# One quarter of a shared expert moved behind the routed experts, and the router's decisions moved to earlier points

## What was changed

TensorE, ScalarE and VectorE run three quarters of the shared expert ahead of the routed tiles and the fourth behind them. The routing steps of VectorE and the rank products of TensorE stand at other places between the blocks, and the two first steps of the cross attention on VectorE (mixing and normalising token tiles 0 and 1) stand between the outputs of the fourth quarter. The loads of context tiles wait for the fourth quarter's last value product, which reads XTA.

```diff
--- before.py
+++ after.py
@@ -318,10 +318,10 @@
                     body(At(LOOP_FROM + 2 * j + u, u, LOOP_FROM // 2 + j, True))
             alone(body, *range(loop_end, end))
 
-        def attention_pair(eng, k, body):
-
-
-            for st in range(-3 if k == 2 else -1, NT - 1):
+        def attention_pair(eng, k, body, first=None):
+
+
+            for st in range((-3 if k == 2 else -1) if first is None else first, NT - 1):
                 body(k, st)
             for i in range(-1, 3):
                 body(k, NT + i)
@@ -416,6 +416,8 @@
                     wait(sp, "v_ps", 0, tf - 1)
                     load_ctx(tf + 2)
                 if k == 2 and live(tf):
+                    if tf == 0:
+                        sp.wait_ge(sh["a_ps"], 16)
                     wait(sp, "cs_ps", 2, tf - 1)
                     sp.dma_start(CXT[:, tf % 2, :, :, :], a["ctxT"][:, one(tf), :, :, :]).then_inc(s["cxt"][tf % 2], 16)
                 if k == 1:
@@ -907,7 +909,7 @@
                 if m == 0:
                     act.preload_act_table(ACT.Gelu)
                     act.wait_ge(s_load[2], 16 * (len(MLP_LOADS) - 1))
-                    for g in range(4):
+                    for g in range(3):
                         shared_group(g, g == 0)
                 else:
                     for st in range(NT + 3, NT + 5):
@@ -918,6 +920,7 @@
                     clear_pads(act, 1, range(1, E1, 2))
                 row_steps(act, MOE[m]["n"], -1, lambda at: expert_step(m, at))
                 if m == 0:
+                    shared_group(3, False)
                     act.preload_act_table(ACT.Exp)
                     act.wait_ge(q["gate"], 1)
                     nc.scalar.activation(gate[:], gate[:], ACT.Exp).then_inc(q["gate_e"], 1)
@@ -1340,7 +1343,6 @@
 
                 q = ms[m]
                 if m == 0:
-                    nc.vector.tensor_tensor(gate[:], tops[:, 1, :], tops[:, 0, :], ALU.subtract).then_inc(q["gate"], 1)
                     dve.wait_ge(q["gate_e"], 1)
                     then(nc.vector.tensor_scalar(gate_1[:], gate[:], 1.0, None, ALU.add))
                     then(nc.vector.reciprocal(wts[:, 0, :], gate_1[:]))
@@ -1366,20 +1368,33 @@
                                                    in1=SG[:, j % 2, :], op0=ALU.add, op1=ALU.mult).then_inc(sh["hid"], 1)
                     if g == 0 and j < 2:
                         take_logits(0, NT - 2 + j)
-                    if g < 2 and j == 0:
-                        route_logits(0, g)
-                        route_first(0, g)
-                    if g < 2 and j == 1:
-                        route_second(0, g)
-                    if g < 2 and j == 2:
-                        route_onehot(0, g)
-                    if g < 2 and j == 3:
-                        route_positions(0, g)
-                    if g == 2 and j == 0:
+                    if (g, j) == (0, 0):
+                        route_logits(0, 0)
+                        route_first(0, 0)
+                    if (g, j) == (0, 1):
+                        route_second(0, 0)
+                        route_onehot(0, 0)
+                    if (g, j) == (0, 3):
+                        route_positions(0, 0)
+                        route_logits(0, 1)
+                        route_first(0, 1)
+                    if (g, j) == (1, 0):
+                        route_second(0, 1)
+                        route_onehot(0, 1)
+                    if (g, j) == (1, 2):
+                        route_positions(0, 1)
+                    if (g, j) == (1, 3):
                         route_table(0)
-                    if g == 2 and j == 1:
+                    if (g, j) == (2, 0):
                         route_packed(0)
+                    if g == 2 and j == 2:
+                        nc.vector.tensor_tensor(gate[:], tops[:, 1, :], tops[:, 0, :], ALU.subtract).then_inc(ms[0]["gate"], 1)
+                if g == 3:
+                    route_weights(0)
+                    attention_step(2, -3)
                 for t in range(4):
+                    if g == 3 and t == 2:
+                        attention_step(2, -2)
                     nc.vector.tensor_tensor(X[:, one(4 * g + t), :], X[:, one(4 * g + t), :], bs2[:].unsqueeze(1), ALU.add
                                             ).then_inc(sh["bias"], 1)
                     dve.wait_ge(sh["bias"], 4 * g + t + 1)
@@ -1448,7 +1463,7 @@
                     route_weights(1)
                 row_steps(dve, MOE[m]["n"], 0, lambda at: expert_step(m, at))
                 if m == 0:
-                    route_weights(0)
+                    shared_group(3)
                 if m == 1:
                     dve.wait_ge(q["xna"], NT)
 
@@ -1458,7 +1473,7 @@
                     token_steps(dve, final_step, 0, NT + 1)
 
             for m in range(2):
-                attention_pair(dve, 2 * m, attention_step)
+                attention_pair(dve, 2 * m, attention_step, None if m == 0 else -1)
                 moe(m)
 
 
@@ -1752,9 +1767,10 @@
                         route_logits(0, NT - 2)
                     if first and j == 2:
                         route_logits(0, NT - 1)
+                        route_ranks(0, 0)
+                    if g == 1 and j == 1:
+                        route_ranks(0, 1)
                 pe.wait_ge(sh["hid"], 4 * g + 4)
-                if g < 2:
-                    route_ranks(0, g)
                 if first:
                     wait(pe, "res", 1, NT)
                 for t in range(4):
@@ -1819,6 +1835,9 @@
                             route_ranks(1, g)
                         route_logits(1, st - 4)
                 row_steps(pe, MOE[m]["n"], -1, lambda at: expert_step(m, at))
+                if m == 0:
+                    pe.wait_ge(q["y_sb"], MOE[m]["n"])
+                    shared_group(3, False)
                 if m == 1:
                     token_steps(pe, final_step)
 
```

## The program it belongs to

```python
def _L0_ffn_ref(x, Ws1, bs1, Ws2, bs2, We1, be1, We2, be2, Wr, br):   # D = 256, E = 12
    ys = _geglu(xf @ Ws1 + bs1) @ Ws2 + bs2             # shared expert, hidden 512
    logits = (xf @ Wr + br) / TAU
    top_val, top_idx = jax.lax.top_k(logits, 2)
    top_w = jax.nn.softmax(top_val, axis=-1)
    ...
    h = jnp.einsum('nd,edh->enh', xf, We1) + be1[:, None, :]   # routed experts, hidden 768
    act = _geglu(h)
    yE = jnp.einsum('enh,ehd->end', act, We2) + be2[:, None, :]
    yr = jnp.einsum('end,ne->nd', yE, w)                # only two experts per token count
    return (ys + yr).reshape(B, T, Dm)
...
x = x + _L0_ffn_ref(_layernorm(x, axis=-1), ...)
x = x + _L1_xattn_ref(_layernorm(x, axis=-1), ctx_1024, ...)  # argmax of q.ctx picks a context row per token
```

## The kernel as it stood

| What | Before |
|---|---|
| median of 3 runs | 1237.08 us |
| profiled execution: time, span | 1238.72 us, 1236.9 us |
| busy: PE (TensorE), DVE (VectorE), ACT (ScalarE), POOL (GpSimd) | 1098.7, 564.5, 468.0, 242.2 us |
| mean granted TensorE clock | 0.939 of full speed |
| first product of quarters 1, 2, 3, 4 | 199.60, 227.03, 249.45, 271.20 us |
| first transpose of a routed tile | 292.95 us |
| scatters on POOL, first to last issue | 222.60 to 263.88 us |
| last result of a routed tile on VectorE | 647.15 us, 0.42 us long |
| first transpose of the second layer's cross attention | 659.70 us |
| its context tiles: first load issued | 647.97 us |

### Its profile

The page is one execution under the profiler, slowest core; times in us unless marked ns, Lnnn a source line. Parts: engine busy times, 40 slices in busy tenths (PEclk is TensorE's granted clock), DMA queues, the critical chain, the costliest instruction groups (busy, mean ns, idle before and its releaser), DMA issues.

```text
span 1236.9 us, 30942 instructions
## 1 busy us (share of the span) xinstructions
PE 1098.7 (89%) x10800; PEld 918.9 (74%) x10800; DVE 564.5 (46%) x1803; ACT 468.0 (38%) x1307; POOL 242.2 (20%) x297
## 2 busy tenths in 40 slices
PE   6997778999999999999995898799982999999956
PEld 5885455557999999999983676476652999999933
DVE  5885664542222222222224886478864222222343
ACT  4664652112222222222221555466641444444401
POOL 2221340540000000000005551133534000000054
PEclk9998988999999999999997999899975999999967
DMA  7331325243353118431346773111214535244334
GB/s 214 75 72 40 88 60 164 86 162 120 123 164 92 49 47 284 123 121 47 101 145 221 229 222 103 21 43 45 69 45 156 177 119 174 69 144 133 82 98 115
DMA packets 111936, 143.43 MB, mean 116 GB/s; under 512 B 49616, under 2 KB 97872, under 8 KB 106832
## 3 DMA queue, kind: packets, MB, share of 16 engines
q1 hardware_dynamic: 102896, 120.48, 32.7%
q0 software_dynamic: 6912, 18.88, 4.9%
q10 hardware_dynamic: 2016, 2.66, 0.7%
HBM read 108.67 MB, written 33.30 MB: 115 GB/s over the span
## 4 chain that ended last, share of the span: by engine, by line
PE 69%; DMA 7%; issue 5%; DVE 4%; ACT 4%; POOL 2%; SPq 1%; DVEq 0%; POOLq 0%
PE ps L1786 14%; PE pq L1786 7%; PE pk L1786 7%; PE pp L1795 7%; PE po L1795 6%; DMA W<-in_W 3%; PE py L1490 3%; PE pq L1490 2%; DMA GY<-expert_rows,packed 2%; PE ps L1520 2%; PE px L1476 2%; PE po L1632 2%; PE ps L1738 1%; PE pk L1644 1%; PE pp L1555 1%
## 5 line engine op out<-in xcount | busy, mean ns | idle before, releaser
L1401 DVE SCALAR_TENSOR_TENSOR HB<-ps,W,GS 128x128 f32<-128x128 f32 x414 | 126.1, 346 | 284.8 <-PE ps L1786 284.8
L1786 PE MATMUL ps<-XT,W 128*128 128x128 f32 x1656 | 219.3, 275 | 0.0
L1786 PEld LDWEIGHTS ps<-XT,W 128*128 128x128 f32 x1656 | 202.2, 193 | 0.0
L634 POOL DMA_INDIRECT GY<-expert_rows,packed x64 | 63.4, 991 | 640.5 <-DMA expert_rows<-YS 618.4
L671 ACT COPY XT<-px 128x256 f32<-128x256 f32 x146 | 54.3, 372 | 263.8 <-PE px L1476 262.7
L1786 PE MATMUL pq<-XT,W 128*128 128x128 f32 x832 | 111.5, 277 | 3.1 <-DMA W<-in_W 3.0
L1786 PE MATMUL pk<-XT,W 128*128 128x128 f32 x824 | 109.0, 275 | 1.6 <-DMA W<-in_W 1.6
L1786 PEld LDWEIGHTS pq<-XT,W 128*128 128x128 f32 x832 | 102.1, 193 | 5.0 <-issue 3.0
L890 ACT ACTIVATE GS<-pk,W 128x128 f32<-128x128 f32 x206 | 64.6, 364 | 106.0 <-PE pk L1786 106.0
L1786 PEld LDWEIGHTS pk<-XT,W 128*128 128x128 f32 x824 | 100.2, 192 | 1.9 <-DMA W<-in_W 1.8
L890 ACT ACTIVATE GS<-pq,W 128x128 f32<-128x128 f32 x208 | 65.2, 364 | 93.7 <-PE pq L1786 93.7
(11 more groups left out here) (221 smaller groups left out, 1803.0 us busy)
## 6 DMA issues: line engine op xcount, KB each, us to landing
W<-in_W SPq DMA_DIRECT2D x12, 1542.0 KB, 7.2
CXT<-in_ctxT SPq DMA_DIRECT2D x16, 1028.0 KB
XS<-sorted_rows SPq DMA_DIRECT2D x82, 128.0 KB, 2.0
b<-in_b SPq DMA_DIRECT2D x82, 128.0 KB, 3.2
expert_rows<-YS SPq DMA_DIRECT2D x82, 128.0 KB, 2.9
W<-in_W SPq DMA_DIRECT2D x9, 1028.0 KB, 5.7
W<-in_W SPq DMA_DIRECT2D x12, 768.0 KB, 5.8
v_rows<-VS SPq DMA_DIRECT2D x48, 136.0 KB
```

Of the source, the lines that this page charges most:

```text
L634: nc.gpsimd.indirect_dma_start(out=GY[:, t % 2, c, :], out_offset=None, in_=expert_rows[m], in_offset=bass.IndirectOffsetOnAxis(ap=packed[ ...
L1401: last = nc.vector.scalar_tensor_tensor(out=HB[:, u, 2 * r + i, :], in0=bank[3 + par][:, i * P:(i + 1) * P], scalar=bias, in1=GS[:, par, i ...
L1786: last = mm(bank[bk][:, i * P:(i + 1) * P], W1[:, u, col:col + P], XT[:, u, c, :], start=(c == 0), stop=(c == 1))
```

## A guess before measuring

TensorE was taken to bound the kernel. Routed tiles starting 15.1 us earlier, less 10.8 us lost behind them, gave 4.3 us net; 2.5 us more from the clock gave 1230.3 us, range 1225 to 1236.

## On the chip

Change in run time: -0.33%.

| What | Before | After |
|---|---|---|
| median of 20 runs each | 1238.49 us (1234.56 to 1243.32) | 1234.37 us (1230.61 to 1240.41) |
| ratio, 95% interval | | 0.9967 (0.9954 to 0.998) |
| profiled execution: time, span | 1238.72, 1236.9 us | 1230.61, 1228.8 us |
| mean granted TensorE clock of that execution | 0.939 | 0.951 |

What follows compares the result with a forecast made beforehand.

Steps and rivals of the forecast that it cites:

- routed tiles start earlier: Ahead of the routed tiles: with one quarter moved behind them, they start about 15.1 us earlier, near 277.8.
- first quarter longer: First shared-expert quarter: rank matmuls wait for the one-hot sums, with residual additions behind positions and next logits; 3.6 us lost.
- second quarter longer: Second quarter: the 4.5 us table delays residual additions that free output banks, and ranks wait about a microsecond; 3.0 us lost.
- the quarter behind them, less the idle hole: Behind the routed tiles: the moved quarter takes 22.9 us, so the first attention transpose moves from 659.70 to 670.5; 10.8 us lost.
- clock behind the border, scores and next steps: Behind the moved quarter: without the hole the clock stays up for query projection, scores and next steps; 2.5 us gained.
- the strongest way to slower: Second layer's cross attention: context tiles land 15 us later, scores and gathers wait 7 us, no clock gained; 1240 us.

## Looking back

### Why the prediction was right in its direction and too large

Main cause of the measured outcome: moving the quarter into the idle hole is worth over twice what the whole change gained, and the routing decisions pulled forward with it (VectorE's steps and TensorE's rank products at earlier places) took more than half of that back. With the quarter moved and the decisions left in their old places the kernel took 1230.25 us, ratio 0.9918 to the kernel before, run beside it; the whole change has 0.9967. With the decisions pulled forward alone it became slower, 1248.1 us, ratio 1.0067.

The forecast's terms against the traces, from the second block of the first quarter to the first weighting (the group of 32 products) of the second layer's cross attention, in us gained:

| Term | Forecast | Measured |
|---|---|---|
| routed tiles start earlier | 15.1 | 13.47 |
| of that, first quarter longer | -3.6 | -5.2 |
| of that, second quarter longer | -3.0 | -3.1 |
| routed tiles themselves | 0 | -0.6 |
| the quarter behind them, less the idle hole | -10.8 | -11.1 |
| clock behind the border, scores and next steps | 2.5 | 3.3 |
| sum | 6.8 | 5.05 |

The chain before, where the second block of the first quarter, the second quarter and the third start (start us, us, what):

```profile
206.45 1.81 PE pp L1738 x4
...
227.20 1.72 PE ps L1738 x4
...
249.62 1.72 PE ps L1738 x4
```

The same places after, with the slow gate product of the fourth block:

```profile
205.66 1.81 PE pp L1753 x4
...
218.42 3.15 PE pp L1753 x4
...
231.60 1.72 PE ps L1753 x4
...
257.10 1.72 PE ps L1753 x4
```

- Right: the idle of 12.58 us behind the routed tiles takes up part of the quarter. The quarter and its border take 23.70 us after (633.48 to 657.18), where the hole took 12.59 (647.11 to 659.70).
- Right: the early routing chain on VectorE holds TensorE up. The second quarter was 25.50 us long (231.60 to 257.10), 22.42 before: the ranks wait 1.01 us, and the table of the routed tiles, 4.3 us of VectorE, stands ahead of the additions that free the output banks, where TensorE waits 1.53 us. This is a reading of the traces; the medians don't show it, since the kernel without these 3 us (all decisions in their old places) took 1230.25 us and the one that keeps them (one rank product alone put later) 1230.11.
- The step that failed is the size of the first quarter's loss, estimated at 3.6 us for the ranks' wait for the one-hot sums and for later residual additions, and measured at 5.2 (25.94 us from 205.66 to 231.60, against 20.75 from 206.45 to 227.20). The length of the stop was about right: the forecast read 3.9 us for it (214.4 to 218.3 us in the trace before), and it took 3.81. But the forecast had no term for slower products behind the stop. The trace shows a granted clock of 0.63 in the 4.6 us behind the stop, and a gate product that holds the chain for 3.15 us in place of 1.81. These 1.3 us and slower rank products (0.97 us in place of 0.68) make up the 1.6 us by which the estimate was short; the forecast's whole sum was too high by 1.75. With that one rank product behind the fourth block, the stop is 0.28 us, no product there is slow, the routed tiles start 5.3 us earlier, and the kernel took 1230.11 us, ratio 0.9917. The Trainium skill, "TensorE: Matmul & The Clock Gate", section "HAM oscillation — how this bites in real kernels", says that a wait for a DMA between bursts of matmuls can drop TensorE to half rate, so that the next burst starts slow. Here the wait was for VectorE, and the clock of 0.63 behind the stop of 3.81 us agrees.
- The other terms came out close to the forecast in sum, partly by luck: the routed tiles and the border took 0.9 us more, and the clock behind the border gave 0.8 more.
- The forecast placed the clock's gain only behind the border, where it came true: the query projection took 1.17 us, not 2.09, with a granted clock of 1.00 over the first 3.4 us behind the quarter, where it was 0.50 over the first 5.7 us behind the hole. It didn't ask whether the new stop in front would set off the same thing.
- What was named as the strongest way to slower, context tiles that land late because their loads wait for the moved quarter, did not happen. Their loads went out at 648.02 us, and the scores started at 659.48, 0.04 us after the queries were copied.
- The medians show 4.1 us where the trace counts 5.05; that lies inside the interval of 2.5 to 5.7. The further 2.3 us by which the profiled span is shorter lie behind the last place that the change touches, and aren't claimed for it.
- Were the early decisions needed? Hardly. With the quarter moved and the decisions in their old places, the last scatter goes out at 264.53 us and the routed rows are loaded from 269.48, 2.4 us ahead of the first routed transpose at 271.87; one later tile waits 0.99 us. The early order cost 8.3 us at that point: from the second block's gate product to this transpose it took 73.18 us, without it 64.90.

### What to carry to other kernels

Filling an idle hole of the engine that bounds the kernel pays in full only if no wait for another engine is put in front of it to get there. Look first whether the helper chain is late at all in its old place, since here its end met the new deadline to within a microsecond. An instruction that waits for another engine belongs behind the work that is already ready: here the next gate product stood behind the waiting rank product and waited with it, and the place of that one product was worth 5.3 us. And a stop of TensorE, where it bounds the kernel, is to be priced with the slow products behind it, not by its length alone.

### What the runs showed of the hardware that was not expected

A stop of 3.8 us in the middle of dense work was followed by a lower clock in both kernels that had it. With the whole change the granted clock was 0.63 over the next 4.6 us, and with the decisions pulled forward alone 0.58 over 7.2 us: the gate product took 3.36 and 3.67 us in place of 1.96, and in the second kernel the value product behind it took 2.66 us in place of 1.88. A stop of 1.61 us, in the kernel with the quarter moved alone, left the products behind it at the usual speed (1.92 us).

Shorter pauses further on did not always leave the clock up. Behind the first gather of context rows in the second layer it was 1.00 with the whole change (first row), and lower with the quarter moved alone (second row) and with the one rank product placed later (third row). The gathers took 4.75, 4.93 and 4.90 us; TensorE had other work for part of that time, and its last wait for the rows was 1.44, 1.62 and 1.59 us.

```profile
667.00:671.70 4.70, 4.08 (x41) 3.19 (x42) 2.97 (x14) 2.59 (x9) 3.45 (x4) 1.00 0.64 238
```

```profile
660.60:667.00 6.40, 6.12 (x45) 4.59 (x46) 2.87 (x14) 2.60 (x9) 3.46 (x4) 0.73 0.69 212
```

```profile
660.60:668.00 7.40, 6.94 (x44) 5.50 (x45) 2.97 (x14) 2.60 (x9) 3.51 (x5) 0.62 0.59 192
```

What decides between these was not tried. Among the twenty executions of the changed kernel, that of 1230.61 us had a mean granted clock of 0.951 and that of 1240.41 us one of 0.939; the clock may be part of their spread, which no run shows.
